# A Mamba-style block and an FP4 feed-forward on one core: fp32r down projection, token-major delta/B/C, convolution out of PSUM

## The diff under test

Down projection, delta/B/C, convolution, limits, order.

- Down projection: the transposed hidden block and the down weights are split into a high fp32r part (ACT) and a remainder (DVE), and three passes of six fp32r products replace six fp32 products.
- Delta, B, C: the tokens go on partitions. `u` is the stationary operand and 48 weight columns move; softplus and delta*B then work on 128x64 instead of 128x512; each of d, delta*B and C is repeated eightfold by ACT and transposed back by four PE transposes.
- Convolution: the taps read the projection's PSUM bank directly instead of an SBUF copy; the three tokens carried from one tile to the next go a separate way (`keep_tail`, `carry` on POOL, `join_carry`).
- Limits: the block limits are written with a gap after every 2 (x) or 4 (h) columns; their negative is made by ACT (`negate`) instead of DVE. The rescaled block is written in place.
- Order: the lists of steps of all engines have a new order and new lags (shown for PE in part).

```diff
-FIRST_SLOT, LAST_SLOT = -4, 44
+FIRST_SLOT, LAST_SLOT = -16, 52
...
             def down(k):
                 pe.wait_ge(*hq_set.done(k.n))
-                for i in range(FK):
-                    last = pe.matmul(ffn_b[1][:, 0:DM], hq_t[:, i, :], wd_t[:, i, :], start=i == 0, stop=i == FK - 1)
...
+                passes = [(hq_hi, wd_hi), (hq_hi, wd_lo), (hq_lo, wd_hi)]
+                for n, (v, w) in enumerate(passes):
+                    for i in range(FK):
+                        last = pe.matmul(ffn_b[1][:, 0:DM], v[:, i, :], w[:, i, :], start=n == 0 and i == 0,
+                                         stop=n == len(passes) - 1 and i == FK - 1)
...
-                last = pe.matmul(proj_b[b][0:BCROWS, :], wbc_t[:, m, :], u[t.j][:, m, :], start=m == 0, stop=m == ME - 1)
...
+                for m in range(ME):
+                    last = pe.matmul(by_state(proj_b[b][:, c * 3 * NS:(c + 1) * 3 * NS]), u[t.j][:, m, c * P:(c + 1) * P],
+                                     wbc_t[:, m, :].rearrange("p (g n) -> p g n", n=2 * NS)[:, :, 0:NS], start=m == 0, stop=m == ME - 1)
...
-            def spread_rows(t, r, b, done):
...
-                pe.matmul(proj_b[b][:], spread[0:BCROWS, r, :], bcs[:], start=True, stop=True).then_inc(done.sem, 1)
+            def spread_rows(t, src, ready, b, done):
+
+                pe.wait_ge(*ready.done(t.n))
+                for c in range(NC):
+                    last = pe.transpose(proj_b[b][:, c * P:(c + 1) * P], src[:, c, :], ident)
+                last.then_inc(done.sem, 1)
...
-            def conv_in(t, m, b):
...
-                act.activation(xi[:, m, TAPS - 1:], proj_b[b][:], ACT.Copy).then_inc(xi_set[m].sem, 1)
+            def keep_tail(t, m, b):
...
+                    act.activation(tail[:, m, :], proj_b[b][:, TILE - (TAPS - 1):], ACT.Copy).then_inc(tail_set.sem, 1)
...
-                dve.scalar_tensor_tensor(u[t.j][:, m, :], xi[:, m, k:k + TILE], param("conv_w")[:, m * TAPS + k:m * TAPS + k + 1],
-                                         u[t.j][:, m, :], ALU.mult, ALU.add).then_inc(conv[m].sem, 1)
...
+                dst = u[t.j][:, m, i:]
+                dve.scalar_tensor_tensor(dst, proj_b[b][:, 0:TILE - i], param("conv_w")[:, k:k + 1], dst,
+                                         ALU.mult, ALU.add).then_inc(conv[m].sem, 1)
...
+            def bc_delta(t, b):
...
+                dve.tensor_tensor(xb[:], src, dt_bias[:].unsqueeze(1).broadcast_to([P, NC, 2 * NS]), ALU.add).then_inc(xb_set.sem, 1)
+
+            def input_gain(t):
...
+                dve.tensor_tensor(dbs[:], expo[:], xb[:, :, NS:], ALU.mult).then_inc(dbs_set.sem, 1)
...
-                dve.tensor_scalar(qinv[q][:], qmax[q][:], TIE / 6.0, TIE * 1e-12, ALU.mult, ALU.max).then_inc(q_inv[q].sem, 1)
-                dve.tensor_scalar(qneg[q][:], qmax[q][:], -1.0 / 6.0, -1e-12, ALU.mult, ALU.min).then_inc(q_inv[q].sem, 1)
+                a, b = ROWS[q]
+                lim = qlim[q][:, :, 0:b]
+                dve.tensor_scalar(lim, qmax[q][:].rearrange("p (a b) -> p a b", b=b), TIE / 6.0, TIE * 1e-12,
+                                  ALU.mult, ALU.max).then_inc(q_inv[q].sem, 1)
...
+            def negate(q, n):
...
+                act.activation(qneg[q][:].rearrange("p (a b) -> p a b", b=b), qlim[q][:, 0:QSH[q] // b, 0:b], ACT.Copy,
+                               scale=-1.0 / TIE).then_inc(q_neg[q].sem, 1)
...
+            def hq_low(k):
+                dve.wait_ge(*hq_hi_set.done(k.n))
+                dve.tensor_tensor(hq_lo[:], by_k(tr[:, HQ_AT:]), hq_hi[:], ALU.subtract).then_inc(hq_set.sem, 1)
...
             def step(s):
...
+                if (t := tile(s, -14)):
                     free_t(t.n, xn_lo_set[0])
                     project(t, 0, 0, True, x_ps[0])
...
+                if (t := tile(s, -11)):
+                    free_t(t.n, gz_set[1])
+                    spread_rows(t, d_rep, d_rep_set, 1, d_ps)
+                if (t := tile(s, -13)):
+                    free_t(t.n, conv[1])
+                    project(t, 3, 1, False, x_ps[3])
+                if (t := tile(s, -12)):
+                    free_t(t.n, conv[3])
+                    project(t, ME + 1, 1, False, z_ps[1])
```

More of the change, by code:

```diff
@@ L322, in step @@
             def step(s):
-                if (k := chunk(s, 3)):
+                if (i := gu_piece(s, 1, 1)) and i.n:
+                    load_gu(i)
+                if (t := tile(s, -3)) and t.n:
+                    load_tile(t)
+                if (k := chunk(s, 2)):
                     load_chunk(k)
-                if (t := tile(s, -5)) and t.n:
-                    load_tile(t)
-                if (i := gu_piece(s, -1, 1)) and i.n:
+                if (i := gu_piece(s, 0, 0)) and i.n:
                     load_gu(i)
-                if (k := chunk(s, 10)):
+                if s == 3:
+                    load_down(Piece(1))
+                if (k := chunk(s, 9)):
                     store(k)
[L331 to L334, removed]
             for s in range(FIRST_SLOT, LAST_SLOT):
@@ L506, in step @@
[L506 to L511, removed]
+                if (t := tile(s, -11)):
+                    project_bc(t, 1, 0)
+                if (t := tile(s, -10)):
+                    free_t(t.n, db_set)
+                    project(t, ME + 2, 0, False, z_ps[2])
+                if (k := chunk(s, -6)):
+                    free(s, (out_ready, -3), (h_mul[1], -5))
+                    if k.n == 1:
+                        pe.wait_ge(*wd_set.done(1))
+                    gate_up(k, 1)
@@ new lines, in step @@
+                if (t := tile(s, -10)):
+                    free_t(t.n, cmask[0], cmask[1], cmask[2])
+                    project(t, ME + 3, 1, False, z_ps[3])
+                if (t := tile(s, -12)):
+                    free_t(t.n, conv[2])
+                    project(t, ME + 0, 0, False, z_ps[0])
+                if (k := chunk(s, -9)):
+                    free(s, (hq_set, -4), (xq_set, -6), (ut_set, -9), (h_set, -8))
+                    chunk_state(k)
+                if (k := chunk(s, -6)):
+                    free(s, (h_mul[0], -6), (h_mul[2], -5))
+                    if k.n == 1:
+                        pe.wait_ge(*wd_set.done(1))
+                    gate_up(k, 2)
@@ L517, in step @@
[L517 to L520, removed]
+                if (k := chunk(s, -10)):
+                    free(s, (h_set, -9), (hq_set, -4), (xq_set, -6), (ut_set, -9))
+                    chunk_transpose(k)
+                if (t := tile(s, -11)):
+                    project_bc(t, 3, 0)
+                if (t := tile(s, -14)):
                     free_t(t.n - 1, gz_set[3])
@@ L534, in step @@
[L534 to L539, removed]
+                if (k := chunk(s, -9)):
+                    free(s, (hq_set, -4), (m_set, -9), (x1_set, -8))
+                    chunk_out(k)
+                if (k := chunk(s, -7)):
+                    free(s, (ut_set, -10), (h_set, -9), (hq_set, -4), (xq_set, -6))
+                    transpose_xq(k)
@@ L540, in step @@
+                if (i := gu_piece(s, -13, 0)):
+                    transpose_gu(i, (0, 0, 0, 0, 0, 0, 0, 0, 0, 1, 1, 1)[i.n])
+                if (k := chunk(s, -4)):
+                    free(s, (h_mul[1], -6), (out_ready, -3))
+                    down(k)
+                if (t := tile(s, -14)):
                     free_t(t.n, xn_lo_set[0])
                     project(t, 0, 0, True, x_ps[0])
-                if (t := tile(s, 0)):
+                if (k := chunk(s, -10)):
+                    free(s, (x1_set, -9), (hq_set, -4), (m_set, -9))
+                    chunk_m(k)
@@ L548, in step @@
[L548 to L558, removed]
@@ L585, in step @@
-                if (t := tile(s, 0)):
-                    free_t(t.n, xi_set[1], u0_set[1])
-                    project(t, 3, 1, False, x_ps[3])
+                if s == -6:
+                    pe.wait_ge(*h_mul[0].done(1))
+                    pe.wait_ge(*h_mul[1].done(0))
+                    transpose_down(Piece(1), 12)
+                if s == -9:
+                    transpose_down(Piece(0), 9)
+                if (k := chunk(s, -5)):
+                    free(s, (xq_set, -7), (ut_set, -10), (h_set, -9), (hq_set, -4))
+                    free(s, (m_set, -10), (x1_set, -9), (hq_set, -4))
+                    chunk_hq(k)
@@ L589, in _ @@
+                if (t := tile(s, -11)):
+                    free_t(t.n, da_set)
+                    spread_rows(t, c_rep, c_rep_set, 1, c_ps)
+                if (k := chunk(s, -10)):
+                    chunk_y(k)
+                if (i := gu_piece(s, -13, 1)):
+                    transpose_gu(i, (0, 0, 0, 0, 0, 0, 0, 0, 0, 1, 1, 1)[i.n])
             pe.wait_ge(*consts_in.done(0))
@@ L776, in make_spread, with make_bias @@
+                act.activation(wd_hi[:, 1, cols], ffn_b[0][:, 0:P], ACT.Copy)
+                act.activation(wd_hi[0:FLAST, 0, cols], ffn_b[0][0:FLAST, P:2 * P], ACT.Copy).then_inc(wd_hi_set.sem, 1)
```

(315 more changed lines are left out.)

628 lines of the change are left out of this document (186 added, 442 removed).

## The program it belongs to

```python
x = x + mamba(layernorm(x)); x = x + ffn(layernorm(x))
# mamba: 512 inner channels, 16 states, 4 convolution taps
xi, z = split(x @ W_in.T)
u = silu(causal_conv(xi) + conv_b)
B, C = split(u @ W_x.T); delta = softplus(u @ W_dt.T + b_dt)
h = exp(delta * A) * h + u * (delta * B); y = h . C      # per token
y = ((y + u * D) * silu(z)) @ W_out.T
# ffn: 704 hidden channels
q(v) = grid[searchsorted(mid, |v / s|)] * sign(v) * s,  s = max(max|block| / 6, 1e-12)
h = silu(q(x) @ q(w_gate).T) * (q(x) @ q(w_up).T)
out = q(h) @ q(w_down).T
```

## The kernel as it stood

| | |
|---|---|
| time, median of 3 | 604.07 us (603.15 to 604.33) |
| the profiled execution | 603.41 us, span 601.6 us |
| PE busy / weight load | 543.7 us (90%) / 448.3 us (75%) |
| DVE busy | 534.9 us (89%) |
| ACT busy | 398.0 us (66%) |
| POOL busy | 296.3 us (49%) |
| chain that ended last | PE 65%, issue 10%, DVE 10%, POOL 9%, ACT 3% |

### One profiled run, no edit

The page is one execution under the profiler, slowest core; times in us unless marked ns, Lnnn a source line. Parts: engine busy times, 40 slices in busy tenths (PEclk is TensorE's granted clock), DMA queues, the critical chain, the costliest instruction groups (busy, mean ns, idle before and its releaser), DMA issues.

```text
span 601.6 us, 9896 instructions
## 1 busy us (share of the span) xinstructions
PE 543.7 (90%) x2860; PEld 448.3 (75%) x2860; DVE 534.9 (89%) x1213; ACT 398.0 (66%) x799; POOL 296.3 (49%) x362
## 2 busy tenths in 40 slices
PE   1763688999999999999999999999999999899974
PEld 1522566778888878887888788888888788788763
DVE  5888997999899999999899989999999999887851
ACT  3657668775886668776777678757867487534431
POOL 2354443564456355565465536534555437644430
PEclk9965789999999999999999999999999999999996
DMA  7110110010002000210002000300000000000000
GB/s 281 38 50 18 63 53 1 2 61 19 2 1 89 18 2 2 62 44 2 1 20 79 10 1 1 89 18 19 19 19 19 19 19 19 10 10 17 11 9 17
DMA packets 16229, 18.49 MB, mean 31 GB/s; under 512 B 1584, under 2 KB 15536, under 8 KB 15920
## 3 DMA queue, kind: packets, MB, share of 16 engines
q1 hardware_dynamic: 16176, 17.87, 9.3%
HBM read 13.67 MB, written 4.19 MB: 30 GB/s over the span
## 4 chain that ended last, share of the span: by engine, by line
PE 65%; issue 10%; DVE 10%; POOL 9%; ACT 3%; DMA 1%; SPq 0%; POOLq 0%; DVEq 0%; ACTq 0%
PE ffn L458 14%; PE proj L376 14%; PE ffn L476 10%; PE tr L440 7%; PE y L424 4%; PE proj L385 3%; POOL hq_nrm L1327 2%; PE tr L399 2%; PE tr L465 2%; PE tr L432 2%; DMA hq_src<-in_w_down 1%; POOL hq_out L1336 1%; POOL xq_out L1336 1%; DVE xq_inv L1066 1%; PE tr L408 1%
## 5 line engine op out<-in xcount | busy, mean ns | idle before, releaser
L1336 POOL TENSOR_TENSOR xq_out<-xq_sum,xq_neg 128x256 f32<-128x256 f32 x44 | 38.9, 885 | 131.1 <-DVE xq_sum L1089 115.9
L476 PE MATMUL ffn<-wd_t,hq_t 128*128 128x256 f32 x384 | 90.9, 388 | 1.1 <-ACT hq_t L759 1.1
L1336 POOL TENSOR_TENSOR hq_out<-hq_sum,hq_neg 128x704 f32<-128x704 f32 x34 | 49.5, 1455 | 86.1 <-DVE hq_sum L1089 86.1
L476 PEld LDWEIGHTS ffn<-wd_t,hq_t 128*128 128x128 f32 x384 | 73.1, 195 | 14.3 <-issue 4.9
L936 DVE SCALAR_TENSOR_TENSOR u<-xi,prm,u 128x512 f32<-128x512 f32 x96 | 71.4, 760 | 0.7 <-issue 0.3
L1327 POOL TENSOR_TENSOR hq_nrm<-hq_src,hq_inv 128x704 f32<-128x704 f32 x34 | 53.3, 1569 | 35.9 <-DVE hq_inv L1069 35.9
L751 ACT ACTIVATE sg<-ffn 128x256 f32<-128x256 f32 (+1 forms) x96 | 35.0, 365 | 44.7 <-PE ffn L458 40.9
L458 PE MATMUL ffn<-wgu_hi,xq_hi 128*128 128x512 f32 (+1 forms) x192 | 63.7, 413 | 0.4 <-DVE hq_src L1100 0.4
L440 PE MATMUL tr<-wout_t,yg 128*128 128x256 f32 x256 | 61.6, 384 | 1.6 <-DVE yg L1048 1.6
L376 PE MATMUL proj<-xn_hi,win_hi 128*128 128x512 f32 x128 | 45.5, 438 | 13.7 <-DVE xn_lo L926 9.6
L458 PE MATMUL ffn<-wgu_hi,xq_lo 128*128 128x512 f32 (+1 forms) x192 | 56.6, 376 | 0.0
(11 more groups left out here) (152 smaller groups left out, 1458.9 us busy)
## 6 DMA issues: line engine op xcount, KB each, us to landing
xf<-in_x SPq DMA_DIRECT2D x8, 512.0 KB, 3.6
xr<-in_x SPq DMA_DIRECT2D x32, 128.0 KB, 2.0
out<-xr SPq DMA_DIRECT2D x32, 128.0 KB, 1.7
xq_src<-in_w_gu SPq DMA_DIRECT2D x12, 128.0 KB, 2.1
cst<-in_consts SPq DMA_DIRECT2D x1, 1176.0 KB, 6.1
u<-in_w_in_t SPq DMA_DIRECT2D x1, 1024.0 KB, 8.2
hq_src<-in_w_down SPq DMA_DIRECT2D x2, 352.0 KB, 6.0
wout_t<-in_w_out_t SPq DMA_DIRECT2D x1, 512.0 KB, 9.0
```

Source lines behind the costliest of these rows:

```text
L476: last = pe.matmul(ffn_b[1][:, 0:DM], hq_t[:, i, :], wd_t[:, i, :], start=i == 0, stop=i == FK - 1)
L1336: pool.tensor_tensor(qout[q][:], qsum[q][:], qneg[q][:].unsqueeze(2).broadcast_to([P, QSH[q], BLK]), ALU.mult).then_inc(q_done[q].sem, 1)
```

## Measured

Faster: a run takes 3.6% less time than it did.

The changed kernel takes 581.76 us (median of four runs, 579.32 to 584.28) where the kernel before takes 603.81: a ratio of 0.9636, 95% interval 0.9583 to 0.9689. It is 22 us faster.

The account below looks back on a forecast made before the run. TensorE, busy for all of 50.00 us in the steady stretch, was taken to bound the kernel. 604 - 15 - 4 = 585, plus 3 us given back: 588 us, 8 times in 10 within 575 to 603.

Parts of the forecast that it names:

- The three passes save 0.48 us a chunk, 15 us: Down projection on TensorE: fp32r takes 2.1 us a chunk instead of 2.59, saving 15 us over 32 chunks.
- Delta, B and C save 4 us on TensorE: Delta/B/C projection: 3.4 to 2.2 us a tile, spreads some 0.7 more; net 4 us saved over eight tiles.
- the 0.7 that the forecast put down without a row: Spreads on TensorE: three 512-column products become twelve transposes, some 0.7 us more a tile.
- VectorE ends below its old time, so it doesn't take over: VectorE: remainder adds near 0.95 us a chunk; faster limits save 29 us, and delta arithmetic shrinks to 64 elements.
- Give back 3 us for the deeper pipeline: Whole kernel: deeper pipeline and a delta chain with more handovers add 3 us, 585 to 588 us.
- The strongest rival: PSUM banks held through three taps and longer delta chain stall TensorE 3.5 us a tile: 613 us; slower overall 0.11.

## Afterwards

### Why the prediction was right in the time, and where its steps failed

The forecast was 588 us (575 to 603), and the kernel took 581.8: right in direction, and 22 us gained where 16 were forecast.

**The main cause is two parts that gain more together than one by one: the fp32r passes of the down projection, and the end of VectorE's wait in the limits.** Put back alone, the fp32 down projection cost 14.6 us and limits without gaps 14 to 18 us; with both put back the kernel took 604.64 us, the time of the kernel before. Taken one after the other, by the ratios to the kernel before (603.8 us):

| from the kernel before to the changed one | us | step |
|---|---|---|
| the rest: tokens on partitions, convolution from PSUM, negative on ScalarE, new order | 598.4 | -5.4 |
| and VectorE makes the remainders of the hidden block and the down weights | 605.6 | +7.2 |
| and limits with gaps | 596.6 | -9.0 |
| and three fp32r passes instead of fp32 | 581.8 | -14.8 |

The interval of each ratio is 0.25 to 0.3% to either side, 0.53% for the last, so a step is known to 2 to 4 us. In another order the steps differ: with the passes in place the gaps are worth 14 to 18 us, not 9, and without the gaps the passes 5 to 9 us, not 15. The down projection as a whole, remainder included, is worth about 7.6 us in this order of steps; the gaps pay for the remainder. About 2 of the remainder's 7.2 us may be not VectorE's load but TensorE's wait for the remainder in the last two chunks, 2.0 us each, where it waits 1.0 for ScalarE's part alone.

Point by point:

- **"The three passes save 0.48 us a chunk, 15 us": right.** A chunk's down projection went from 2.59 to 2.21 us, 0.38 us or 12 us in 32 chunks; putting fp32 back cost 14.6, and made a tile of four chunks start 1.88 us later (65.28 against 63.40), 0.47 us a chunk.
- **"Delta, B and C save 4 us on TensorE": mis-sized.** A record of 48 columns was priced at the 0.07 us of 16-column ones and took 0.10, so a tile needs 4 x 0.82 = 3.28 us against 3.4 by the prediction's scale. Each spread by transposes takes 0.39 to 0.43 us where one product took 0.24. For three spreads that is 0.5 us a tile, near the 0.7 that the forecast put down without a row. Net it costs some 0.4 us a tile, 3 us, instead of saving 4.
- **"VectorE ends below its old time, so it doesn't take over": true (534.9 to 504.7 us), but the step behind it failed.** The limit was forecast at about 200 ns and the new remainder at 0.95 us a chunk, both without a reason or a row, and they measured 173 ns and 0.955 us. The relief was entered as a condition, worth nothing in the sum, because TensorE showed 50.00 of 50 us busy. That row did not exclude waits. With nothing but the limit and its negative written with gaps in the kernel before, VectorE was relieved by 22 us, and that kernel became 8 us faster and still showed 50.00 of 50. The profile's note says that the ends of matmuls are modelled, so a short wait can lie under a busy record. What showed it was the spacing of tiles there (64.39 to 63.93 us), and in the changed kernel the spacing without and with gaps (65.25 and 63.40 us) and VectorE's share of the chain (24% and 11%). In the kernel before, the middle has the smaller part of the gain: 1.8 of the 6.2 us between the two profiles lie in four tiles of it, 3.5 before them.
- **"Give back 3 us for the deeper pipeline": the wrong sign.** The rest of the change, run alone with an fp32 down projection and limits without gaps, gained about 5 us on the whole. In the middle it costs 1 us a tile, so the gain lies in filling and draining: in the first 75 us TensorE is busy for 43.8 us with the rest alone, 44.0 in the changed kernel and 37.9 before. Its granted clock, a mix of the levels of 1.2 and 2.4 GHz there, was 0.84 with the rest alone and 0.80 before in these 75 us, 0.95 and 0.98 in the next 75; what that is worth was not separated. Which of the new order, the convolution, the token-major delta and the negative on ScalarE made the gain is open; none was run alone.
- **The strongest rival, stalls on held banks and on the longer delta chain, 613 us, did not come.** One such wait shows in the middle, the input projection behind the copy of delta*B, up to 0.5 us a tile and not 3.5. With the 0.4 us of TensorE's own work above, it would make up most of the 1 us a tile that the rest costs in the middle (an estimate).

The errors offset in part: 7 us too much for delta, B and C, nothing for a relief of VectorE that offset its new load and more, and 3 us given back to an order that gained. That 588 came within 6 us of 581.8 is therefore in part luck.

How the limit comes to wait is told by the traces: in each long use it ends 0.03 to 0.04 us after the GpSimd operation it started beside, and written to a tile with a gap after every second column it takes 173 ns beside the same kind of operation. The Trainium skill, page "SBUF — State Buffer", section "SBUF: two separate sides", has VectorE and GpSimd share one port pair under an exclusive lock, held for a whole instruction, that VectorE needs in its two-port modes. The traces of this case agree with such a wait: 868 ns on average, 173 where the limit is written with gaps. The page "VectorE: DVE Perf Modes" of the Trainium skill, section "What auto-detection actually checks", says when such a mode is taken: a single source and the destination in SBUF, with outermost dimensions longer than one that are both even or equal. The 0.7 us saved a use agrees with a way out of the mode: the change writes nine rows of two columns, an odd count, and they fit that rule as long as the 18 columns they are made from count as one row (nine rows on both sides would be equal). No run shows how they count, and which of gap and odd count does it was not tried.

### What to carry to other kernels

A small VectorE operation that takes far longer than its neighbours of the same size may be waiting; lay its end beside GpSimd's, and when you mend it look at the next operation of its kind, which may inherit the wait. An engine shown as busy for all of a stretch can still be held back, so price a relief of the second engine too: read the spacing of equal pieces of work and the chain's shares, not the busy time alone. A faster product that needs a remainder has to be paid on the engine that makes it; here that cost 7.2 us, half of the 14.8 that the product gained.

### What the runs showed of the hardware that was not expected

- The wait passes on. With the limit of 16 blocks out of GpSimd's way, the next operation of the same form, its negative, went from 162 to 809 ns, and 28.5 of the 30.6 us stayed.
- Products with few moving columns cost more than their columns: fp32 records of 48 columns took 0.10 us and those of 16 columns 0.07 us, with 128 columns of weights loaded for each, where scaling the 0.216 us of an fp32 record of 256 columns gives 0.04 and 0.01 us.
